# A two-layer graph kernel: new step order in its merged stage, separate row buffers, 16-bit broadcast lines

## The diff under test

Three things change. The nodes of the merged stage run two steps behind the edge ends (LAG = 2), so there are 51 steps with units where there were 49: two with ends alone, 47 with both, two with nodes alone. In a step, attention of the group before is now scored, exponentiated, weighted and joined, in place of joining one group while scoring the next; TensorE puts the join last. The five shared raw buffers become three for nodes and two for ends, and GpSimd fetches dst rows ahead of messages, and puts sums two steps behind its fetch in place of three. The broadcast lines become 16 bits wide: `src_line` is cast to uint16 on the chip and written to DRAM once, `cut_line` is bfloat16.

```diff
-    RAW = 5
+    RAW_NODES = 3
+    LAG = 2
-    cut_line = nc.dram_tensor("cut_line", (EP,), F32, kind="Internal").ap()
+    cut_line = nc.dram_tensor("cut_line", (EP,), BF16, kind="Internal").ap()
+    src_line = nc.dram_tensor("src_line", (EP,), U16, kind="Internal").ap()
-        cut = carve(2, GE)
-        src_row = carve(2, GE, dt=I32)
+        cut = carve(2, GE, dt=BF16)
+        src_row = carve(2, GE, dt=U16)
-        att_row = carve(GE, dt=I32)
+        att_row = carve(GE, dt=U16)
+        for s in range(G + LAG):
+            if s >= LAG:
+                k_node[2 * (s - LAG)] = len(units)
+                units.append(("nodes", 2 * (s - LAG)))
+            if s < G:
+                k_ends[s] = len(units)
+                units.append(("ends", s))
+            if s >= LAG:
+                k_node[2 * (s - LAG) + 1] = len(units)
+                units.append(("nodes", 2 * (s - LAG) + 1))
@@ GpSimd, merged stage
-            for g in range(G + 3):
-                if g < G:
-                    wait(pool, e_src_added, g - 1)
-                    ...
-                        fetch(m2_got[:, g % 2, j, :], m2_table, ptr[:, t:t + 1], e_m2_got[g % 2])
-                    k = 3 * g + 1
-                    wait(pool, u_pre_made, k - RAW + 1)
-                    ...
-                        fetch(raw[k % RAW][:, j, :], node_table[0:N, :], dst_t[:, t:t + 1], e_dst_got[g % 2])
-                b = g - 3
+            for s in range(G + 2):
+                if s < G:
+                    if s >= 2:
+                        wait(pool, u_pre_made, k_ends[s - 2] + 1)
+                    ...
+                        fetch(raw_ends[s % 2][:, j, :], node_table[0:N, :], dst_t[:, t:t + 1], e_dst_got[s % 2])
+                    wait(pool, e_src_added, s - 1)
+                    ...
+                        fetch(m2_got[:, s % 2, j, :], m2_table, ptr[:, t:t + 1], e_m2_got[s % 2])
+                b = s - 2
@@ VectorE, merged stage, order of one step after the change (b = s - 1)
+                    nc.vector.reciprocal(rstd[:, v, :], var[:, v, :]).then_inc(l_rstd_made, 1)
+                    ...
+                    leaky_c1(k_node[n1])
+                    ...
+                    unit_sum(k_node[n], x1_of(n))
+                    ...
+                    leaky_c1(k_ends[s])
+                    nc.vector.tensor_tensor(c2, c2, m2_got[:, w], ALU.add).then_inc(e_src_added, 1)
+                    ...
+                    compared.then_inc(e_same_made, 1)
+                    ...
+                    made.then_inc(e_prod_made, 1)
+                    ...
+                    nc.vector.tensor_scalar(clipped[:], scores[:], -CLIP, CLIP, ALU.max, ALU.min).then_inc(e_clip_made, 1)
+                    measure(group_x(s), moments[:, w], 3 * TG, TG)
+                    unit_sum(k_node[n1], x1_of(n1))
+                    ...
+                    made.then_inc(e_val_made, 1)
+                    leaky_c1(k_node[n1 + 1])
+                    unit_sum(k_ends[s], dst_pre)
+                    ...
+                    variance(s, (l_measured, l_halves_added, l_spread_made, l_var_made), moments[:, w], apart, squares,
@@ TensorE, merged stage, order of one step after the change
+                    turned(raw_ends[s % 2][:, :, 2 * D:NODE]).then_inc(e_dxT_done, 1)
+                    root(k_node[n1])
+                    turned(dst_pre).then_inc(e_dstT_done, 1)
+                    second(k_node[n2_before + 1])
+                    root(k_ends[s])
+                    ...
+                    done.then_inc(e_q_done, 1)
+                    ...
+                    done.then_inc(e_kv_done, 1)
+                    second(k_node[n1])
+                    turned(group_x(s)).then_inc(e_srcT_done, 1)
+                    root(k_node[n1 + 1])
+                    second(k_ends[s])
+                    ...
+                    done.then_inc(e_joined, 1)
@@ host side: the line is loaded as rows and cast on VectorE
+            nc.vector.tensor_copy(src_row[:, 0, 0:TILES], src_i[:])
-        "src_line": src_line,
+        "src_rows": src_line.reshape(tile, -1),
```

More of the change, by code:

```diff
@@ L7 @@
 I32 = mybir.dt.int32
+U16 = mybir.dt.uint16
 ALU = mybir.AluOpType
@@ L149, in gnn_program @@
         spare_i = carve(TILES, dt=I32)
+        src_i = carve(TILES, dt=I32)
         next_i = carve(TILES, dt=I32)
@@ L161, in gnn_program @@
         carve = carver(arena, ARENA)
-        raw = [carve(TG, NODE) for _ in range(RAW)]
+        raw_nodes = [carve(TG, NODE) for _ in range(RAW_NODES)]
+        raw_ends = [carve(TG, NODE) for _ in range(2)]
         unit_xT = carve(2, GE)
@@ L207, in x1_of, with nodes_of, raw_of @@
         def x1_of(n):
-            return group_c(n // 2) if n % 2 == 0 else group_x(n // 2 - 1)
+            return group_c(n // 2) if n % 2 == 0 else group_x(n // 2)
+        units, k_node, k_ends = [], {}, {}
+        for s in range(G + LAG):
[8 more added lines that the diff above has]
+                units.append(("nodes", 2 * (s - LAG) + 1))
+        def nodes_of(s):
+            return 2 * (s - LAG) if LAG <= s < G + LAG else None
+        def raw_of(k):
+            kind, i = units[k]
+            return raw_nodes[i % RAW_NODES] if kind == "nodes" else raw_ends[i % 2]
         src_loaded = sem("src_loaded")
@@ L429, in _ @@
             sp.wait_ge(sum_puts_made, 1)
-            for g in range(G + 1):
-                if g < G:
[L432 to L438, removed]
+            for s in range(G + LAG):
+                b = s - 1
+                if 0 <= b < G:
                     wait(sp, e_same_made, b)
@@ L441, in _ @@
                                  ).then_inc(e_row_in, 16)
+                n1 = nodes_of(s)
+                if n1 is not None:
+                    for n in (n1, n1 + 1):
+                        k = k_node[n]
+                        wait(sp, u_root_done, k - 1)
+                        sp.dma_start(unit_xT[0:D, k % 2, :], x_columns[:, n * GE:(n + 1) * GE]).then_inc(n_xT_in[n % 2], 16)
+                        if n >= RAW_NODES:
+                            wait(sp, u_pre_made, k_node[n - RAW_NODES] + 1)
+                        sp.dma_start(raw_of(k), unit_rows(node_table, n)).then_inc(n_raw_in[n % 4], 16)
             wait_all(sp, e_put, PUT)
@@ L494, in _ @@
                     t = g * TG + j
-                    fetch(kept_x[:, TG + t, :], x, src_t[:, t:t + 1], a_got[g % 4])
+                    fetch(kept_x[:, t, :], x, src_t[:, t:t + 1], a_got[g % 4])
             pool.wait_ge(a_stored, 16 * G)
@@ new lines, in normalize @@
+                                                scale=rstd[:, t % 2, at + r:at + r + 1],
+                                                bias=shift[:, t % 2, at + r:at + r + 1])
+                return made
+            for s in range(G + LAG + 2):
+                t, b, n1, n2_before = s - 1, s - 1, nodes_of(s), nodes_of(s - 1)
+                if 0 <= t <= G + LAG:
+                    wait(act, l_var_made, t + 1)
+                    nc.scalar.activation(var[:, t % 2, :], var[:, t % 2, :], ACT.Sqrt,
+                                         bias=eps[:, 0:1]).then_inc(l_std_made, 1)
+                if s < G:
+                    k = k_ends[s]
+                    wait(act, e_dxT_done, s + 1)
+                    wait(act, u_root_done, k - 1)
+                    nc.scalar.copy(unit_xT[0:D, k % 2, :], bank[4][0:D, :]).then_inc(e_dxT_made, 1)
+                if n1 is not None:
+                    slope_c1(k_node[n1])
+                if 0 <= b < G:
+                    wait(act, e_dstT_done, b + 1)
+                    wait(act, e_kv_done, b)
+                    nc.scalar.copy(endsT[0:D, 1, :], bank[4][0:D, :]).then_inc(e_dstT_made, 1)
+                if n2_before is not None:
+                    slope_c2(k_node[n2_before + 1])
+                if s < G:
+                    slope_c1(k_ends[s])
+                if 0 <= b < G:
+                    wait(act, e_q_done, b + 1)
+                    wait(act, e_score_made, b)
+                    nc.scalar.copy(rows_of(q_sb), bank[4][:, 0:TG * D]).then_inc(e_q_copied, 1)
+                measured_n1, measured_n2 = nodes_of(t), nodes_of(t - 1)
+                if measured_n1 is not None or measured_n2 is not None:
+                    wait(act, l_shift_made, t + 1)
+                if measured_n2 is not None:
+                    made = normalize(t, measured_n2 + 1, 0)
+                    if measured_n1 is None:
+                        made.then_inc(l_x1_made, 1)
+                if 0 <= b < G:
+                    wait(act, e_clip_made, b + 1)
+                    wait(act, e_joined, b)
+                    nc.scalar.activation(vals[:, :, D:DV], clipped[:], ACT.Exp).then_inc(e_exp_made, 1)
+                if n1 is not None:
+                    slope_c2(k_node[n1])
+                if s < G:
+                    wait(act, e_srcT_done, s + 1)
+                    wait(act, e_q_done, s)
```

(213 more changed lines are left out.)

91 lines of the change are left out of this document (19 added, 72 removed).

## What the kernel has to compute

```python
N, E, D, HEADS = 50000, 25000, 96, 4          # nodes, edges, width, heads; dst is sorted
def conv(x, src, dst, edge_attr, W_msg, W_edge, W_root, b):
    msg = x[src] @ W_msg + edge_attr @ W_edge
    agg = segment_max(msg, dst, num_segments=N)          # empty segments give 0
    return agg + x @ W_root + b
c1 = leaky_relu(conv(x, ..., W1_msg, W1_edge, W1_root, b1))
c2 = leaky_relu(conv(c1, ..., W2_msg, W2_edge, W2_root, b2))
x1 = layernorm(x + c2)
q, k, v = x1[src] @ qW, x1[dst] @ kW, x1[dst] @ vW       # per edge, 4 heads
e = exp(clip(sum(q * k per head), -10, 10))
res = segment_sum(e / (segment_sum(e, src)[src] + 1e-8) * v, src)
out = layernorm(x1 + (x1 + res))
```

## Where the time went without the edit

| what | value |
| --- | --- |
| median of three runs | 1991.14 us |
| the profiled execution's own time, and its span | 1998.35 us, 1996.6 us |
| PE busy | 1328.1 us (67%) |
| DVE busy | 1280.7 us (64%) |
| ACT busy | 867.3 us (43%) |
| POOL busy | 1394.7 us (70%) |
| granted TensorE clock, mean | 0.826 |
| DMA, mean of the first stage from 50 to 250 us | 290 GB/s, share 1.03 |
| DMA, mean from 1100 to 1300 us (merged stage) | 152 GB/s, share 0.65 |

### One profiled run, no edit

One profiled execution on the slowest core, in us unless ns is written; L12 is line 12 of the kernel. 1 busy time (PEld: TensorE's weight loads), 2 busy tenths in 40 slices (PEclk: granted clock), 3 DMA queues, 4 the chain that ended last, 5 costly groups with the idle time before them and its releaser, 6 DMA issues.

```text
span 1996.6 us, 26714 instructions
## 1 busy us (share of the span) xinstructions
PE 1328.1 (67%) x7940; PEld 1014.8 (51%) x7940; DVE 1280.7 (64%) x4634; ACT 867.3 (43%) x1849; POOL 1394.7 (70%) x1215
## 2 busy tenths in 40 slices
PE   4666565555556555658998998988988988970000
PEld 2444443334334433437777777777777777760000
DVE  5777783343433343448777777778777777765997
ACT  1111111111112111126656656656666566564998
POOL 7777706777777777757777777877777777744442
PEclk9778886777877777779999999999999999995555
DMA  8999988777777777646656666666666666634775
GB/s 238 293 290 287 292 247 201 196 190 184 197 185 186 190 200 192 158 146 163 149 145 159 150 148 157 148 151 162 142 153 160 133 163 159 134 85 145 236 240 175
DMA packets 322964, 365.79 MB, mean 183 GB/s; under 512 B 159531, under 2 KB 252163, under 8 KB 322821
## 3 DMA queue, kind: packets, MB, share of 16 engines
q1 hardware_dynamic: 256965, 276.91, 46.1%
q0 software_dynamic: 65856, 87.18, 24.3%
HBM read 236.59 MB, written 146.56 MB: 192 GB/s over the span
## 4 chain that ended last, share of the span: by engine, by line
DVE 32%; PE 17%; issue 4%; ACT 2%; DMA 1%; POOL 1%; DVEq 0%; SPq 0%; ACTq 0%; POOLq 0%
DVE arena L806 8%; PE bank L1102 8%; DVE arena L920 3%; PE bank L1048 3%; DVE arena L834 3%; PE bank L1051 2%; PE bank L1062 2%; PE bank L1058 2%; DVE arena L880 2%; DVE arena L904 2%; DVE arena L837 1%; DVE arena L907 1%; DVE arena L829 1%; DVE kept_x L837 1%; DVE kept_c L849 1%
## 5 line engine op out<-in xcount | busy, mean ns | idle before, releaser
L474 POOL DMA_INDIRECT arena<-m_table,ptr x392 | 432.0, 1102 | 121.3 <-issue 117.3
L546 POOL DMA_INDIRECT sum_table<-arena,put_sum x196 | 310.3, 1583 | 97.9 <-issue 56.2
L518 POOL DMA_INDIRECT node_table<-arena x196 | 201.6, 1029 | 71.6 <-issue 57.3
L474 POOL DMA_INDIRECT arena<-node_table,dst_t x196 | 188.8, 963 | 85.2 <-issue 49.3
L773 DVE TENSOR_TENSOR arena<-bank,arena 96x512 f32<-96x512 f32 x49 | 33.6, 687 | 334.2 <-ACT arena L583 334.2
L1011 PE MATMUL bank<-ident,arena 128*96 128x128 f32 x392 | 85.3, 388 | 229.0 <-DMA arena<-m_table,ptr 228.8
L474 POOL DMA_INDIRECT kept_x<-x,arena x196 | 189.6, 967 | 59.9 <-issue 59.4
L583 ACT ACTIVATE arena<-bank 96x512 f32<-96x512 f32 x49 | 29.0, 592 | 434.0 <-PE bank L1011 434.0
L602 ACT ACTIVATE arena<-bank 96x512 f32<-96x512 f32 (+1 forms) x294 | 152.9, 537 | 145.6 <-PE bank L1051 78.9
L1011 PEld LDWEIGHTS bank<-ident,arena 128*96 128x96 f32 x392 | 70.8, 242 | 270.6 <-DMA arena<-m_table,ptr 268.5
L829 DVE TENSOR_TENSOR arena<-bank,arena 96x512 f32<-96x512 f32 x147 | 99.6, 677 | 165.8 <-ACT arena L602 165.8
(11 more groups left out here) (137 smaller groups left out, 3133.9 us busy)
## 6 DMA issues: line engine op xcount, KB each, us to landing
arena<-node_table SPq DMA_DIRECT2D x98, 576.0 KB, 4.9
node_table<-arena SPq DMA_DIRECT2D x49, 768.0 KB
arena<-src_line SPq DMA_DIRECT2D x98, 256.0 KB, 4.1
sum_table<-arena SPq DMA_DIRECT2D x51, 400.0 KB, 6.7
arena<-sum_table SPq DMA_DIRECT2D x48, 400.0 KB, 3.8
arena<-cut_line SPq DMA_DIRECT2D x98, 192.0 KB, 4.4
arena<-x_columns SPq DMA_DIRECT2D x98, 192.0 KB, 3.7
node_table<-x SPq DMA_DIRECT2D x48, 384.0 KB, 6.1
```

The lines of the kernel that those rows point to most:

```text
L474: return pool.indirect_dma_start(out=into, out_offset=None, in_=table, in_offset=bass.IndirectOffsetOnAxis(ap=idx, axis=0)).then_inc(done, 16)
L518: pool.indirect_dma_start(out=node_table, in_=m12[:, b % 3, j, :], in_offset=None, out_offset=bass.IndirectOffsetOnAxis(ap=put_agg[:, t:t ...
L546: pool.indirect_dma_start(out=sum_table, in_=sums[:, b % 2, j, :], in_offset=None, out_offset=bass.IndirectOffsetOnAxis(ap=put_sum[:, t:t ...
```

## A guess before measuring

In the merged stage, GpSimd's twelve indirect DMAs (17.8 us a step) and the chain of waits (17.76 us) almost coincide as limits. 1991 + 5 (merged stage) - 22 (first stage) - 4 (second stage) = 1970 us, range 1938 to 2004.

## Measured

Slower: a run takes 0.64% more time than it did.

The kernel is slightly slower: 2007.66 us against 1993.91 us (medians of nine runs each), a ratio of 1.0064 with a 95% interval of 1.0036 to 1.0093. The compared runs of every kernel are of one state.

What follows compares the result with a forecast made beforehand.

Steps and rivals of the forecast that it cites:

- The 16-bit lines: First two stages: broadcast lines of half the bytes gain 22 us in the first stage and 4 us in the second.
- the wait for the broadcast: First stage: VectorE waits 1.4 us for the broadcast src line in each of 26 groups of 5.8 us.
- that floor (5.1 us): First stage: GpSimd's fetches at 1.27 us each allow no group under 5.1 us, so up to 34 us can be gained.
- the 4 us: Second stage: close to its eight indirect DMAs a group, so only 4 us of gain is taken.
- GpSimd as a floor: Merged stage: twelve indirect DMAs a step cost 17.8 us, and the change keeps them.
- The chain between join and values: Merged stage: transposes add 0.9 to 1.7 us on TensorE, VectorE loses about 1.1 us; 17.6 to 18.4 us a step.
- the sum has +5: Merged stage: the new chain over 47 full steps costs about +5 us in all, range -10 to +30.
- The start of the sum: Merged stage before the change: the chain of waits turns once in 17.76 us, from TensorE through ACT and VectorE.
- The other side: Merged stage stretches 0.8 us or more a step, first stage gains only 15 us; about 2010 us; slower by over 0.5%: 0.16.
- The partial steps at both ends: Merged stage: those at the start replace fetch wait, those at the end the old attention tail; counted as zero.

## Afterwards

### Why the prediction was wrong

The prediction was 1970 us and faster; measured was 2007.66 us, 0.64% slower (interval 0.36% to 0.93%). The 16-bit lines gain 31 us when they are put into the old kernel alone (1964.65 us). The new step order of the merged stage costs about 43 us and takes that back; in the traces a step goes from 18.71 to 19.64 us and the stage from 956.8 to 998.1 us. The main cause is one choice in that order: GpSimd puts the sums two steps behind its fetches in place of three, and its queue then waits for the join. With the puts one step later, and nothing else changed, the kernel took 1973.32 us, so 35 of the 43 us come back. The other 9 us lie in the rest of the new order and were not taken apart. (In single traces the split is less clear: 19.64 us a step, 19.18 with the later puts, 18.70 with the lines alone.)

**The 16-bit lines: right, and the first stage sized too small.** The forecast was 22 us in the first stage, from the wait for the broadcast and from half the bytes, and 4 us in the second. In the traces the first stage ends 32 us earlier (GpSimd's first layer-2 fetch starts at 267.7 us, not 300.1), and 30 to 31 us earlier in the four other kernels with these lines. The first stage runs at 5.0 us a group, which is GpSimd's pace of four fetches at 1.25 us; the forecast had named that floor (5.1 us) and stopped short of it. The second stage is 8.5 us shorter in the trace of the changed kernel but 3 to 5 us in the four others, so the 4 us were right.

**GpSimd as a floor: right, and not enough.** The prediction said that its twelve indirect DMAs a step, 17.8 us, stay as they are. They do, and in the kernel with the later puts and with VectorE's weighted values moved ahead of a node unit's sum and statistics the step is that long, 17.81 us (1907.76 us in all). But a queue with almost no spare time must also never wait. The failed step is that the prediction treated GpSimd only as a sum of durations and left out the loop through its queue. In the old order the puts stood three steps behind the fetch, and the idle time before them was 34 us in 400, mostly the issue gaps. In the new one they stand two behind, and the join has moved to the end of its step, so the puts wait for it: 59 us idle in 400. The dst fetches of the next step stand behind those puts in the same queue, and the last one lands 6.8 us after its issue began. Copy and release of GpSimd 1.3, puts 7.5, fetches up to the issue of the fourth 4.0, landing 6.8 us: 19.6 us from the end of one join to the start of the transposes, then another 15.3 us to the join two steps on. With the join itself that is 38.7 us for two steps, and the chain passes such a loop 18 times.

**The chain between join and values: terms right, the join too short.** The forecast lengthened TensorE's part by two groups of transposes (0.9 to 1.7 us), shortened VectorE's by about 1.1 us and came to 17.6 to 18.4 us a step. (The middle of these terms is +0.2 us, or +9 us over 47 steps, where the sum has +5.) The step from 1303.94 to 1323.94 us in the trace took 20.0 us. VectorE's part was 10.5 us, as forecast. The transposes, with the wait between them, took 1.6 us, near the upper edge of that estimate. What was mis-sized is the join. It was put in at 2.5 us; here it took 4.1 us, at a mean granted clock of 0.58. With a join of 2.5 us this step would have been 18.4 us, the top of the forecast. The start of the sum was a quick step as well: the 17.76 us read from the old trace hold a join of 2.48 us, but the old steps average 18.71 us, and after one of its slow joins (13 of 44) the next join starts 20.6 us later on average, after a quick one 17.95 us. From 880 to 1760 us the joins average 3.22 us after and 3.03 us before, so their own length accounts for 0.2 of the 0.93 us a step.

**A second, larger gain stood open in both orders.** VectorE makes a node unit's sum and statistics (1.9 us) ahead of the weighted values that the join waits for. Moving that block behind the values in the changed kernel gave 1952.57 us, 57 us less. The old kernel has such a block in the same place on its chain, so this is not a cost that the change brought in; what the same move gives there was not run. The prediction, which compared the two orders, did not ask for it.

**The other side.** The strongest way to a slower kernel was named: an attention loop inside one step that stretches it by 0.8 us or more while the first stage gains only 15 us, ending near 2010 us. The stretch was measured (0.93 us a step) and the total came near (2007.66 us), but partly by luck: the first stage gained twice the 15 us, and most of the stretch is the loop through GpSimd's queue, which was in no case of the prediction. The partial steps at both ends, counted as zero, were not measured by themselves; 47 times 0.93 us makes 44 us and the whole stage lost 41, so the traces show no cost of theirs.

### What to carry to other kernels

When an in-order queue is almost full, moving its work by a step is not neutral. For each item ask what releases it, what stands behind it, and when that lands; a loop over two steps does not show in a chain that before closed in one. In any order place the work that another engine waits for ahead of work that nobody waits for: one block moved on VectorE was worth more (57 us) than the whole narrowing of the broadcast lines (31 us). And before a gain is booked as the undoing of a loss, look whether the old kernel had that cost too. When two loops are near each other, read the next limit after each is removed: here the two moves gave 35 and 57 us alone and 99 us together, and only together did they reach GpSimd's floor of 17.8 us a step.

### What the runs showed of the hardware

The join's twenty matmuls took 2.48 us at a granted clock of 1.0 and 4.59 us at 0.50, the levels of 2.4 and 1.2 GHz, and a time between where the clock changed on the way. How often they were slow went with the idle time just before. With 0.99 us of idle 13 of 46 whole joins (880 to 1760 us) were slower than 2.6 us, with 1.9 us 27 of 42, and over the whole stage none of the 45 joins without idle, in either kernel with the values first. That TensorE's clock falls back after idleness is also what the Trainium skill says ("TensorE: Matmul & The Clock Gate", "What's actually happening"); these counts agree in direction. The idle time does not decide a single join: at the same 0.99 us most were quick. And a moved wait takes the slow clock with it: with the values first TensorE waited 3.30 us for dst rows before 1123.34 us, and the two root matmuls behind that wait took 1.92 us; the same two, without such a wait, took 1.02 us at 1134.98 us. These windows of the changed kernel, and one window of the kernel before, show three such joins (window, its length, busy time and instructions of PE, PEld, DVE, ACT, POOL, granted clock, DMA share, GB/s):

```profile
1087.53:1090.01 2.48, 2.47 (x20) 2.30 (x20) 2.38 (x8) 0.01 (x1) 1.87 (x3) 1.00 0.93 301
1106.47:1111.06 4.59, 4.58 (x21) 4.59 (x22) 3.03 (x12) 0.02 (x1) 1.95 (x2) 0.50 0.55 164
```

```profile
1000.84:1005.43 4.59, 4.59 (x21) 4.59 (x22) 2.30 (x7) 1.07 (x3) 3.34 (x4) 0.50 0.56 176
```

Narrowing an operand helped one compare and not the other. The compare of 512 elements into bfloat16 fell from a median of 486 to 352 ns when its line became uint16. The Trainium skill ("VectorE: DVE Perf Modes", "What auto-detection actually checks") says that a one-source operation in SBUF with even sizes takes a two-port mode, and a faster one if its operands are also 16 bits wide with unit step; with the two and four results a cycle and the 0.96 GHz of that page this is an estimated 0.27 and 0.13 us for 512 elements, plus overhead. The 134 ns that were saved fit that difference; the remaining 0.22 us of each compare would then be overhead, which no run here separates. The compare into float32 gained little: 414 ns mean before, 406 after, over the four widths.

The gain in the first stage has two parts, which no run takes apart. Of the 0.8 us a group, the wait for the broadcast gave 0.5 us (1.4 to 0.9) and the two compares 0.28 us (24.4 us in 26 groups, 19.7 in 30). The DMA engines were full there before and after (share 1.03 and 1.02, 290 and 289 GB/s) and moved fewer bytes for each group.
